# Differential attention with a routed feed-forward: where the turned sums stand, when they are combined, and tokens stored normalised

## The diff under test

- The transposes of a pair's sums go back to `ps_o`, not to `ps_x`. The first value product of the next pair waits for combine; the first side score no longer does, and the second waits for the turned maxima to be read.
- VectorE runs combine after the first two row maxima of the next pair, not ahead of them.
- The projection stage stores the normalised tokens to DRAM and writes the turned tokens to `xT` directly, without the copy from `turned`. GpSimd no longer normalises a tile in each pair, and issues the scatters after the cuts of blocks 0 and 1 and at the pair's end, not after those of blocks 4 to 7.

```diff
 # project_tokens, SyncE
+            sp.wait_ge(xn_done, g + 1)
             if loads:
-                sp.wait_ge(xn_done, g + 1)
-                sp.dma_start(x_in[:, p], x_tiles[bass.ds(g + 2, 1)].rearrange("g p t d -> (g p) t d")
-                             ).then_inc(x_loaded[p], 16)
-            sp.wait_ge(lo_done, g + 1)
-            sp.dma_start(xT[:, :, :, bass.ds(g * GRP, GRP)].bitcast(F32), turned[:, p].bitcast(F32)
-                         ).then_inc(kept[p], 16)
+                sp.dma_start(x_in[:, p], x_tiles[g + 2]).then_inc(x_loaded[p], 16)
+            sp.dma_start(xn_tiles[g], xn[:, p]).then_inc(xn_saved[p], 16)
 # project_tokens, ScalarE
-            nc.scalar.activation(turned[:, p, 0], ps_t[p][:], ACT.Copy).then_inc(hi_done, 1)
+            nc.scalar.activation(xT[:, 0, :, g * GRP:(g + 1) * GRP], ps_t[p][:], ACT.Copy).then_inc(hi_done, 1)
 # attention, SyncE
-            sp.dma_start(token[:, p], x_rows[bass.ds(t, 1)].rearrange("t p d -> (t p) d")
+            sp.dma_start(token[:, p], xn_rows[bass.ds(t, 1)].rearrange("t p d -> (t p) d")
 # attention, GpSimd
-        def finish_token(n, p):
+        def take_rows(n, p):
             pool.wait_ge(token_loaded[p], (n // NB) * 16 + 16)
-            pool.tensor_copy(token_norm[:, p], mean_std[:, bass.ds(n, 1), :].rearrange("p t s -> p (t s)")
-                             ).then_inc(norm_ready, 1)
             pool.tensor_copy(token_rows[:, p], rows[:, bass.ds(n * TOP_K, TOP_K)]).then_inc(token_ready, 1)
-            pool.wait_ge(norm_ready, n + 1)
-            pool.sem_inc(token_seen, 1)
-            pool.tensor_scalar(token[:, p], token[:, p], token_norm[:, p, 0:1], token_norm[:, p, 1:2],
-                               ALU.subtract, ALU.mult).then_inc(token_ready, 1)
 ...
         def step(n, p, adds=True, splits=True, stages=True, clears=()):
+            take_rows(n, p)
             for c in range(QB):
                 for h in range(2):
                     cut_diagonal(n, c, h)
-                if c == 3:
-                    finish_token(n, p)
-                if c >= QB - TOP_K:
-                    scatter_token(n, p, c - (QB - TOP_K))
+                if c < 2:
+                    scatter_token(n, p, c)
 ...
+            for k in range(2, TOP_K):
+                scatter_token(n, p, k)
 # attention, TensorE
         def side(n, p, m):
             if m == 0:
                 pe.wait_ge(stacked, 192 * (n + 1))
-                if isinstance(n, int) and n == 1:
-                    pe.wait_ge(max_turned, 1)
-                elif not isinstance(n, int) or n > 1:
-                    pe.wait_ge(ob_done, n - 1)
+            if m == 1:
+                wait(pe, max_turned, n)
 ...
         def value(n, p, c, bank):
             if c == 0 and bank == 0:
                 pe.wait_ge(v_staged, n + 1)
-                wait(pe, o_copied, n)
+                wait(pe, ob_done, n)
 ...
         def turn_out(n):
             pe.wait_ge(o_copied, n + 1)
-            if isinstance(n, int) and n == NPAIR - 1:
-                pe.wait_ge(ob_done, n)
-            else:
-                pe.wait_ge(max_turned, n + 2)
             for i in range(QB):
-                last = nc.tensor.transpose(ps_x[:, i * P:(i + 1) * P], o_raw[:, i * P:(i + 1) * P], ident[:])
+                last = nc.tensor.transpose(ps_o[:, i * P:(i + 1) * P], o_raw[:, i * P:(i + 1) * P], ident[:])
 # attention, VectorE
-            turned = ps_x[:].rearrange("q (i f) -> q i f", f=P)
+            turned = ps_o[:].rearrange("q (i f) -> q i f", f=P)
 ...
-            if turns:
+            if turns and not sides:
                 combine(n - 1)
             if sides:
                 for m in range(NPART):
                     side_maxima(n + 1, (p + 1) % NB, m)
+                    if turns and m == 1:
+                        combine(n - 1)
```

More of the change, by code:

```diff
@@ L72, in build @@
     slot_out = nc.dram_tensor("slot_results", (NROW, D), F32, kind="Internal").ap()
+    xn_dram = nc.dram_tensor("tokens_normed", (T, D), F32, kind="Internal").ap()
     with ExitStack() as whole:
@@ L100, in build @@
         x_tiles = x.rearrange("b (g t p) d -> (b g) p t d", p=P, t=GT)
-        x_rows = x.rearrange("b (t p) d -> (b t) p d", p=P)
+        xn_rows = xn_dram.rearrange("(t p) d -> t p d", p=P)
         out_tiles = out.rearrange("b (g t p) d -> (b g) p t d", p=P, t=GT)
@@ L115, in build @@
                     project_tokens(nc, ctx, x_tiles, (lq1, lk1, lq2, lk2), wvT, wr, xT, v_all, scores_r, ident,
-                                   lam_sum, rms_eps, wqk, pair_weights, mean_std)
+                                   lam_sum, rms_eps, wqk, pair_weights, mean_std,
+                                   xn_dram.rearrange("(g t p) d -> g p t d", p=P, t=GT))
                 with ExitStack() as ctx:
@@ L121, in build @@
                           (woT, we1, we3, we2, ws1, ws3, ws2), w_raw, wo_raw, raw_loaded, wo_loaded, xg, xg_loaded,
-                          o_free, x_rows, mean_std, rows, slots, scattered,
+                          o_free, xn_rows, rows, slots, scattered,
                           blank, padded)
@@ L130, in project_tokens @@
 def project_tokens(nc, ctx, x_tiles, lams, wvT, wr, xT, v_all, scores_r, ident, lam_sum, rms_eps, wqk,
-                   pair_weights, mean_std):
+                   pair_weights, mean_std, xn_tiles):
     sb = lambda n, s, d=F32: ctx.enter_context(nc.sbuf_tensor(n, s, d))
@@ L140, in project_tokens @@
     std = sb("std", [P, NT])
-    turned = sb("turned", [P, 2, 2, DC, GRP], F32R)
     wv_raw = sb("wv_raw", [P, DC, NV])
@@ L159, in project_tokens @@
         "xt_in_psum", "hi_done", "lo_done", "v_in_psum", "v_copied", "r_copied"))
-    kept = [sem(f"kept{i}") for i in range(2)]
+    xn_saved = [sem(f"xn_saved{i}") for i in range(2)]
     lam_a, lam_b = sem("lam_a"), sem("lam_b")
@@ L194, in _ @@
         for p in range(2):
-            sp.wait_ge(kept[p], 16 * (NG // 2))
+            sp.wait_ge(xn_saved[p], 16 * (NG // 2))
     @block.gpsimd
@@ L220, in normalise @@
             dve.wait_ge(rstd_done, g + 1)
-            if not (isinstance(g, int) and g < 2):
+            if g >= 2:
                 dve.wait_ge(xt_in_psum, g - 1)
+                dve.wait_ge(xn_saved[p], 16 * (g // 2))
             for t in range(GT):
@@ L230, in low_part @@
             dve.wait_ge(hi_done, g + 1)
-            nc.vector.tensor_tensor(turned[:, p, 1], ps_t[p][:], turned[:, p, 0].bitcast(F32), ALU.subtract
+            nc.vector.tensor_tensor(xT[:, 1, :, g * GRP:(g + 1) * GRP], ps_t[p][:],
+                                    xT[:, 0, :, g * GRP:(g + 1) * GRP].bitcast(F32), ALU.subtract
                                     ).then_inc(lo_done, 1)
@@ L278, in high_part @@
             act.wait_ge(xt_in_psum, g + 1)
-            if not isinstance(g, int) or g >= 2:
-                act.wait_ge(kept[p], 16 * (g // 2))
-            nc.scalar.activation(turned[:, p, 0], ps_t[p][:], ACT.Copy).then_inc(hi_done, 1)
+            nc.scalar.activation(xT[:, 0, :, g * GRP:(g + 1) * GRP], ps_t[p][:], ACT.Copy).then_inc(hi_done, 1)
         def values_out(g):
@@ L327, in values @@
             for t in range(GT):
-                cols = slice(t * P, (t + 1) * P)
+                cols = slice(g * GRP + t * P, g * GRP + (t + 1) * P)
                 n = 0
@@ L332, in values @@
                         n += 1
-                        last = nc.tensor.matmul(ps_v[:, t, 0:NV], turned[:, p, a, c, cols], b[:, c, :],
+                        last = nc.tensor.matmul(ps_v[:, t, 0:NV], xT[:, a, c, cols], b[:, c, :],
                                                 start=(n == 1), stop=(n == 3 * DC))
@@ L519, in attention @@
 def attention(nc, ctx, wqk, pair_weights, xT, xT_dram, v_all, ident, lam_sum, o_dram,
-              late_weights, w_late, wo_late, raw_loaded, wo_loaded, xg, xg_loaded, o_free, x_rows, mean_std,
+              late_weights, w_late, wo_late, raw_loaded, wo_loaded, xg, xg_loaded, o_free, xn_rows,
               rows, slots, scattered, blank, padded):
@@ L549, in attention @@
     token_rows = sb("token_rows", [P, NB, TOP_K], I32)
-    token_norm = sb("token_norm", [P, NB, 2])
     ps_s = [ctx.enter_context(nc.psum_tensor(f"ps_s{i}", [P, S], F32)) for i in range(2)]
@@ L564, in attention @@
     token_loaded = [sem(f"token_loaded{i}") for i in range(NB)]
-    norm_ready, token_ready, token_seen = sem("norm_ready"), sem("token_ready"), sem("token_seen")
+    token_ready, token_seen = sem("token_ready"), sem("token_seen")
     part_seen, exp_seen = sem("part_seen"), sem("exp_seen")
@@ L731, in add_heads @@
             pool.tensor_tensor(o_pair[:, p], o_a[:], o_b[:], ALU.add).then_inc(o_done, 1)
-        def finish_token(n, p):
+        def take_rows(n, p):
             pool.wait_ge(token_loaded[p], (n // NB) * 16 + 16)
-            pool.tensor_copy(token_norm[:, p], mean_std[:, bass.ds(n, 1), :].rearrange("p t s -> p (t s)")
-                             ).then_inc(norm_ready, 1)
```

(6 more changed lines are left out.)

## What the kernel has to compute

```python
xn = layernorm(x)                                   # x: 4 x 1024 x 256, float32
q, k, v = xn @ wq.T, xn @ wk.T, xn @ wv.T           # 8 heads, each with two query/key halves of width 32
scores = einsum('bhqd,bhkd->bhqk', q, k) / sqrt(32) # 16 half-heads, causal
attn = softmax(scores + causal)
attn = attn[:, :8] - attn[:, 8:] * lmbda            # lmbda from l_q1, l_k1, l_q2, l_k2
o = rms_norm_in_groups(attn @ v) * (1 - L_INIT)
attention = o @ wo.T
top_w, top_i = top_k(softmax(xn @ w_router), 4)     # 16 experts, 4 for each token
routed = sum over the four of top_w * (silu(xn @ we1[e]) * (xn @ we3[e])) @ we2[e]
shared = silu(xn @ ws1) * (xn @ ws3) @ ws2
out = x + attention + shared / 5 + routed * 4 / 5
```

## Where the time went without the edit

| | |
|---|---|
| median of 3 runs | 1449.46 us (1448.77 to 1455.95) |
| profiled execution | 1449.2 us, span 1447.5 us |
| busy: TensorE, its weight loads | 1275.1, 813.0 us |
| busy: VectorE, ScalarE, GpSimd | 879.1, 609.4, 532.4 us |
| 500 to 1000 us (attention): TensorE, VectorE, ScalarE, GpSimd busy | 467.21, 294.16, 198.27, 233.81 us |
| TensorE idle before side scores (L817) until combine's last operation (L1020), 150 to 1010 us | 12.4 us, 22 times |
| the same, until a copy into `stack` | 19.8 us, 7 times |
| TensorE idle before value products (L858) until GpSimd's cut | 5.8 us, 7 times |
| VectorE idle before combine's first operation (L1013), "issue" | 18.6 us, 8 times |
| transposes of the sums (L872) of three pairs in a row start at | 510.39, 536.44, 562.46 us |
| copy `xT<-turned`, 8 of 1024 KB, from issue to landing | 5.3 us |
| load of `x_in`, 8 of 512 KB, from issue to landing | 5.3 us |

### Profiler output for the unedited kernel

One profiled execution on the slowest core, in us unless ns is written; L12 is line 12 of the kernel. 1 busy time (PEld: TensorE's weight loads), 2 busy tenths in 40 slices (PEclk: granted clock), 3 DMA queues, 4 the chain that ended last, 5 costly groups with the idle time before them and its releaser, 6 DMA issues. The chain is left out here.

```text
span 1447.5 us, 26398 instructions
## 1 busy us (share of the span) xinstructions
PE 1275.1 (88%) x6756; PEld 813.0 (56%) x6756; DVE 879.1 (61%) x2312; ACT 609.4 (42%) x1061; POOL 532.4 (37%) x993
## 2 busy tenths in 40 slices
PE   5437999999999999999999999984799999999995
PEld 4424444444444454444444454442788888888884
DVE  7666665656656665656656566653554544378875
ACT  3213443343344343344334344334566555454441
POOL 0011534534534443534534444554000000077775
PEclk9857999999999999999999999986899999999997
DMA  7515344344344344344335345357444545347673
GB/s 226 192 43 139 88 118 102 87 119 100 88 102 117 84 109 114 84 113 110 84 95 128 81 102 120 89 175 237 146 157 153 176 161 166 124 139 239 202 246 102
DMA packets 155770, 190.28 MB, mean 131 GB/s; under 512 B 50192, under 2 KB 111120, under 8 KB 154640
## 3 DMA queue, kind: packets, MB, share of 16 engines
q1 hardware_dynamic: 142608, 153.44, 38.5%
q0 software_dynamic: 13056, 35.67, 7.6%
HBM read 73.43 MB, written 56.62 MB: 90 GB/s over the span
## 5 line engine op out<-in xcount | busy, mean ns | idle before, releaser
L939 ACT ACTIVATE probs<-ps_s 128x512 f32<-128x512 f32 (+7 forms) x512 | 306.2, 648 | 443.8 <-PE ps_s L841 441.9
L858 PE MATMUL ps_o<-probs,v_ones 128*64 128x512 f32 (+3 forms) x1536 | 343.1, 527 | 6.0 <-POOL probs L719 5.8
L989 DVE CUSTOM_DVE_ANT_0 masked_part<-ps_x,mask 128x384 bf16<-128x384 f32 (+2 forms) x442 | 219.1, 497 | 169.8 <-PE ps_x L817 160.9
L719 POOL TENSOR_SCALAR_AFFINE_SELECT probs<-probs 128x128 f32<-128x128 f32 x512 | 146.3, 291 | 437.6 <-ACT probs L939 431.3
L817 PE MATMUL ps_x<-stack 96*128 96x512 f32 (+1 forms) x632 | 244.1, 406 | 37.0 <-DMA stack<-qk_lo 20.7
L817 PEld LDWEIGHTS ps_x<-stack 96*128 96x128 f32 x632 | 117.5, 195 | 261.1 <-DVE part_max L989 135.9
L1208 POOL DMA_INDIRECT picked<-slot_results,rows x128 | 132.3, 1034 | 307.2 <-DMA slot_results<-ys 264.2
L841 PE MATMUL ps_s<-stack 97*128 97x512 f32 (+3 forms) x768 | 238.2, 374 | 4.9 <-issue 2.2
L841 PEld LDWEIGHTS ps_s<-stack 97*128 97x128 f32 x768 | 133.1, 194 | 57.2 <-issue 20.7
L992 DVE TENSOR_REDUCE part_max<-ps_x 128x1 f32<-128x512 f32 x190 | 131.1, 690 | 48.5 <-PE ps_x L817 48.5
L748 POOL DMA_INDIRECT slot_tokens<-token,token_rows x128 | 129.5, 1011 | 53.1 <-issue 52.8
(11 more groups left out here) (192 smaller groups left out, 2131.3 us busy)
## 6 DMA issues: line engine op xcount, KB each, us to landing
stack<-qk_hi SPq DMA_DIRECT2D x256, 128.0 KB
xs<-slot_tokens SPq DMA_DIRECT2D x72, 256.0 KB, 2.8
slot_results<-ys SPq DMA_DIRECT2D x72, 256.0 KB, 2.0
stack<-qk_lo SPq DMA_DIRECT2D x128, 128.0 KB
xT<-turned SPq DMA_DIRECT2D x8, 1024.0 KB, 5.3
tokens_turned<-xT SPq DMA_DIRECT2D x32, 256.0 KB, 2.8
xg<-tokens_turned SPq DMA_DIRECT2D x8, 1024.0 KB, 7.4
x_in<-in_L_attn_x SPq DMA_DIRECT2D x8, 512.0 KB, 5.3
```

The costliest lines, as they stand in the source:

```text
L719: pool.affine_select(out=probs[:, at, c * P:(c + 1) * P], in_=probs[:, at, c * P:(c + 1) * P], compare_op=ALU.is_ge, fill=0.0, base=0, pat ...
L858: last = nc.tensor.matmul(ps_o[h * 64:(h + 1) * 64, q0:q1], v_ones[:, p, c, :], probs[:, (2 * c + h) % NP, q0:q1], start=(c == 0), stop=(c ...
L939: nc.scalar.activation(probs[:, s % NP, c * P:S], ps_s[h][:, c * P:S], ACT.Exp, scale=SCALE).then_inc(exped, 1)
L989: nc.vector.tensor_tensor_reduce(masked_part[:, m % 4, 0:width], part, mask[:, GRP - width:GRP], 1.0, -3e38, ALU.add, ALU.max, out).then_i ...
```

## A guess before measuring

The prediction took TensorE to bound attention, one pair of heads every 26.05 us. Its terms, +22 - 8 - 3 - 3, summed to +8 us, so 1457 us, range 1439 to 1472.

## Measured

New time over old: 1.0243, so slower.

The changed kernel took 1488.07 us (median of 4 runs, 1479.55 to 1494.65) against 1449.79 us (4 runs): a ratio of 1.0243, 95% interval 1.02 to 1.0286. Slower, as forecast, but by 38 us and not by 8, and outside the range of 1439 to 1472. The profiled execution of the changed kernel is its fastest one, 1479.55 us; its span of 1477.8 us is 30.3 us over the one before.

What follows compares the result with a forecast made beforehand.

Steps and rivals of the forecast that it cites:

- The wait of ordinary pairs: Attention, head of a pair: value products wait for combine behind the second row maximum, 0.95 us each, +22 us for 23 pairs.
- The gain at the head of a pair: Attention: combine no longer runs ahead of the first side score, which takes about 0.25 us off TensorE's path.
- Eight pairs that open a trip: Attention, loop trip openings: value products start 0.6 us earlier, a shorter stall may spare slow TensorE time; 1 us each, -8 us.
- Projection: Projection stage: a 1 MB copy per group gives way to a 0.5 MB store, so x arrives earlier; estimated -3 us.
- GpSimd's lighter order: GpSimd in attention: its lighter order saves half of the 5.8 us that value products waited for it, -3 us.

## Review

### Why the prediction was right in direction and wrong in size

The main cause of the measured 38 us is one placement with two costs: combine (the division of a pair's sums and the factor lambda, on VectorE) is put behind two row maxima of the next pair. The first value product of each pair now waits for combine. TensorE, the bound, therefore stands still 0.85 us at the head of each ordinary pair, and where it stands still its clock is at the lower level more often. With combine behind one maximum instead of two the kernel took 1434.6 us; with two, and TensorE kept busy through the wait by repeating one product, 1452.5 us; with two as changed, 1488.1 us. So the wait itself is worth about 18 us, and keeping TensorE busy through it 36 us by these medians. The second figure is loose: the changed kernel's runs spread from 1473 to 1523 us, and by another choice of them it is 23 to 39 us. It is also not all the price of the new gap, since combine behind one maximum still had falls of the clock in three of eight pairs and the filled kernel in one. What else the change does brings about 15 us back against 1449.8 us before, almost all of it in the eight pairs that open a trip of the loop: with combine behind one maximum they took 222.5 us together, and 239.7 before.

- **The wait of ordinary pairs, forecast at 0.95 us each: right.** It is 0.92 us (26.03 to 26.95 us for a pair).
- **The gain at the head of a pair, up to 0.25 us: nothing.** Freed of the wait for combine, the scores of the second block start 0.19 us sooner behind the copy (4.09 against 4.28 us), but the next product still waits for the second exponential and starts at 5.00 us in both. The second maximum does run 0.2 us sooner, as forecast.
- **Eight pairs that open a trip, forecast at -8 us: this step failed.** The forecast put 1 us on each for an earlier start and a shorter stall of TensorE. The schedule gained what was forecast and more where the clock held: 27.6 to 27.9 us against 29.8. But in the profile five of the eight had a fall of the clock and took up to 31.8 us, so together they came to +0.5 us. The forecast took the shorter stall for a smaller risk to the clock. In fact the one stall of 2.85 us had been cut into several: 0.3 us and more ahead of the second block's scores, up to 0.3 us ahead of the third side score and mostly 0.9 to 1.2 us ahead of the value products, so that a pair idles 1.9 us of 27.7 where it idled 2.9 of 29.8, and where combine stands behind one maximum 1.3 of 27.1. The fall does not wait for the longest of these gaps: in nine of ten such falls, over two profiles, it begins 5.6 to 6.0 us behind the copy of the sums, before that gap does.
- **The clock of ordinary pairs was missing from the sum: the other half of this failure.** The forecast had no term for it. Two ordinary pairs fell to 0.89 and 0.94 in the profile, where all had held full clock before (+4.4 us), one of the last pairs fell to 0.83, and the slower runs (granted clock 0.924 to 0.926 at 1494.65 us, against 0.936 at 1479.55) had less clock still. Keeping TensorE busy in the gap, at an unchanged 26.95 us for an ordinary pair, took the time from 1488 to 1452.5 us, the granted clock to 0.953 to 0.962, and the falls in pairs that open a trip from five of eight to one of eight.
- **Projection, forecast at -3 us: -2.2 us.** `x_in` landed in 4.3 us and not 5.3, and the first copy of sums came at 152.03 and not 154.22 us. That gain is not robust: with only the tokens and scatters changed TensorE stayed at 1.2 GHz for some 15 us longer before the first copy, which came at 160.48 us, and the kernel took 1460.6 us.
- **GpSimd's lighter order, forecast at -3 us: nothing.** The value products waited 6.8 us for the cut, 5.8 before. The scatter that moved behind the last cut also delays the hand-over to the feed-forward by 1.5 us (7.10 against 5.63 us from the last copy to the last addition of heads), which the sum did not have.

The sum was +22 - 8 - 3 - 3 us. The first term stands, and the projection's nearly. The clock made the second vanish, GpSimd's brought nothing, and the clock of other pairs and what follows the last pair came on top. That makes +30 us in the profiled execution; the median of the runs, at a lower clock still, makes it +38.

The Trainium skill bears on the clock in "TensorE: Matmul & The Clock Gate", section "A second HAM failure mode: psum-queue depth-cycling". It tells of a kernel that cycles through PSUM banks, in which short idle times between groups of matmuls are frequent enough to make the clock swing between half and full rate. The trace agrees: in the changed kernel no gap at the head of a pair is over 1.2 us, and the clock falls in five of eight pairs that open a trip, with the four value products at 1.98 us where they take 1.08. The Trainium skill also says, in Part 1 of the same page, "The HAM clock gate", that the monitor's activity window runs free of the kernel, so that one kernel shows a different number of slow matmuls at its start from run to run. That fits five falls in eight in two profiles of the same kernel, but not in the same pairs; no run here shows that it is the reason.

A fall costs somewhat under half of the time that the clock then stays low. The granted clock was 0.50 for 10.2 us in the pairs of 31.6 to 31.8 us, which is 4 us over 27.7. Where combine comes first it was 0.50 for 3.4 us in the pairs of 28.8 us and for 20.5 us in the one of 35.94, which are 1.6 and 8.7 us over 27.25. What stays open is why the clock stays low so much longer in one pair than in another with the same gaps, how the gap ahead of the value products acts on falls that begin before it, and whether the slower first pair of some kernels is more than chance. No run isolates any of these.

### What to carry to other kernels

Where the bounding engine is handed a new dependence, count what stands ahead of the producer in its own queue: one 0.42 us maximum and the scores it waits for, put ahead of 1.16 us of combine, made 0.92 us in each pair, and moving combine one place forward turned 2.4% slower into 1.2% faster. When TensorE bounds a stage at full clock, price an added gap at more than its length: here the wait cost 18 us, and keeping TensorE busy through it brought back 23 to 39 us more. To split the two, fill the gap with repeated products that change no schedule.

### What the runs showed of the hardware

- Idle time that is cut up is not safe: in pairs that open a trip, a single stall of 2.85 us cost the clock eight times of eight, gaps of some 0.3, up to 0.3 and mostly 0.9 to 1.2 us within some 4 us five of eight in each of two profiles, the same with the last mostly filled one of eight. Most of these falls begin before the last of the gaps.
- VectorE's first operation of a loop trip comes 2.3 to 2.7 us late with no semaphore to wait for, whatever the operation is: a reciprocal before (2.31 us, "issue"), a row maximum after (2.51 us in one pair, 2.73 in another, with its scores there for 1 us or more). Whatever stands behind that operation in VectorE's queue comes late too, so let no urgent result hang on it.
- The price of a fall is how long the clock stays low: 3.4 us at half clock made a pair 1.6 us longer, 10.2 us made it 4 us longer and 20.5 us 8.7. The stretches of the last two, in the changed kernel and where combine comes first:

```profile
320.60:330.85 10.25, 9.21 (x22) 3.25 (x22) 4.50 (x16) 2.63 (x4) 4.11 (x8) 0.50 0.71 181
...
645.60:666.20 20.60, 20.28 (x48) 8.20 (x48) 7.79 (x27) 4.49 (x8) 4.91 (x11) 0.50 0.35 93
```

- After a fall the lower level can hold through a fully busy stretch. In the profile with only tokens and scatters changed, TensorE was busy 5.00 us of each 5 us from 135 to 150 us and its granted clock was 0.50 in all three stretches; in the kernel before it was back at full clock for most of the first of them, the last row here:

```profile
135.00:140.00 5.00, 5.00 (x16) 2.34 (x15) 2.51 (x8) 1.62 (x2) 0.37 (x2) 0.50 0.84 222
140.00:145.00 5.00, 5.00 (x14) 2.00 (x11) 1.26 (x3) 0.24 (x1) 0.99 (x2) 0.50 0.16 47
145.00:150.00 5.00, 5.00 (x15) 1.87 (x14) 1.69 (x5) 1.17 (x2) 0.59 (x2) 0.50 0.00 0
...
135.00:140.00 5.00, 5.00 (x22) 1.90 (x20) 3.31 (x9) 1.51 (x2) 1.20 (x3) 0.91 0.81 187
```
